# Sorting the edges of a two-layer graph network by compare-exchange on VectorE, with self loops in the list

## What was changed

- **Sorting.** `sort_edges` is gone. Each edge becomes one 30-bit key (target, a bit, source) that is read as a positive f32 number, and the keys are sorted by a bitonic network. A partition's row has M columns: 1,024 for the router, 2,048 for the graph. Odd partitions are negated by a sign, so that every comparison has the same direction. First each row is sorted: LB(LB+1)/2 exchanges for M = 2^LB. Then, seven times (j = 1 to 7), the array is turned by TensorE (four 128x128 transposes for each PSUM bank), VectorE moves the banks to SBUF with changed signs, j exchanges follow, the array is turned back and moved, and LB exchanges follow. An exchange is one minimum and one maximum over half the columns each, from one key buffer to the other. In the graph's local phase the first 36 exchanges cover 1,792 columns, all others 2,048. `MINE = Q`, so ScalarE moves nothing.
- The router's counts come from `count_edges`, the former histogram without the padding. Its pairs are stored at once (`store_pairs`); the scatters in `mix_experts` are gone.
- **Self loops.** The graph's list gets one more key per node, so there are at most 225,000 edges and 1,856 tiles in 58 turns instead of 1,760 in 55.
- **Layout.** The sorted keys are stored contiguously, unpadded. The start of each block is found by comparing with the first key of each row and, after one gathered row per block, within the row. A tile is then a slice of 130 keys, fetched by 15 indirect gathers; edges of other blocks in a slice have no effect, since their number lies outside the block.
- **a_dst.** `edge_targets` is gone. The table's row has h, a_src and a_dst (264 or 272 words), all of it is gathered, and `weigh` spreads a_dst of the self loop along its run by scans. The scores are now formed before the turn back, which carries their difference. The accumulator has no column for the maximum.
- **Finishing** loses the own row and the block of small operations.

```diff
+def sort_keys(nc, K, name, src, dst, keys, tag, own):
...
+                def exchange(view):
+                    nonlocal now, n
+                    if n:
+                        dve.wait_ge(stepped, 2 * n)
+                    low, high = view(keys[now])
+                    to_low, to_high = view(keys[1 - now])
+                    tt(to_low, low, high, ALU.min).then_inc(stepped, 1)
+                    tt(to_high, low, high, ALU.max).then_inc(stepped, 1)
+                    now, n = 1 - now, n + 1
...
+                def apart(width, step):
+                    def view(t):
+                        v = t[:, 0:width].rearrange("p (b i s) -> p b i s", i=2, s=step)
+                        return v[:, :, 0, :], v[:, :, 1, :]
+                    return view
...
+                for l in range(1, LB + 1):
+                    width = min(M, live(max(256, 1 << l)))
+                    exchange(mirrored(width, 1 << l))
+                    for k in range(l - 2, -1, -1):
+                        exchange(apart(width, 1 << k))
+                own_moves = 0
+                for j in range(1, PB + 1):
+                    for q in range(MINE):
+                        dve.wait_ge(turned, (j - 1) * 2 * Q + q + 1)
+                        (keep, turn), (o_keep, o_turn) = flips(j, across[q][:, :, :]), flips(
+                            j, columns(keys[1 - now], q))
+                        nc.vector.tensor_copy(o_keep, keep).then_inc(moved, 1)
+                        ts(o_turn, turn, -1.0, None, ALU.mult).then_inc(moved, 1)
+                        own_moves += 2
...
+                    for k in range(j - 1, -1, -1):
+                        exchange(apart(M, 1 << k))
+                    for q in range(MINE):
+                        dve.wait_ge(turned, (j - 1) * 2 * Q + Q + q + 1)
+                        nc.vector.tensor_copy(columns(keys[1 - now], q), home[q][:, :, :]).then_inc(moved, 1)
+                        own_moves += 1
...
+                    for k in range(LB - 1, -1, -1):
+                        exchange(apart(M, 1 << k))
...
+                for j in range(1, PB + 1):                                     # TensorE
+                    for there, at, banks in ((0, place_of(LB, j), across), (j, (place_of(LB, j) + 1 + j) % 2, home)):
+                        pe.wait_ge(stepped, 2 * (ahead(j) + there))
+                        for q in range(Q):
+                            for h in range(4):
+                                mm = nc.tensor.transpose(banks[q][:, h, :],
+                                                         keys[at][:, (4 * q + h) * P:(4 * q + h + 1) * P],
+                                                         K["ident"][:, :])
+                            mm.then_inc(turned, 1)
...
 def sum_messages
-                        slot[a][:, u, 0:DIM + H], None, htab,
+                        slot[a][:, u, :], None, table,
                         bass.IndirectOffsetOnAxis(ap=src[a][:, u:u + 1], axis=0)).then_inc(landed[a], 16)
...
                     if s == 0:
+                        ts(innt[:, :], cont[a][:, 0, :], 0.0, None, ALU.is_equal).then_inc(weighed, 1)
+                        ts(inn[:, :], fm[a][:, :], 0.0, None, ALU.is_equal).then_inc(weighed, 1)
                         dve.wait_ge(a_turned, k + 1)
                         for g in range(G):
+                            m = stt(out=fill[:, g, :], in0=fm[a][:, :], scalar=0.0, in1=inp[:, (G + g) * P:(G + g + 1) * P],
+                                    op0=ALU.is_lt, op1=ALU.mult)
...
                     elif s == 1:
...
+                            m = scan(ad[:, g, :], inn[:, :], fill[:, g, :], 0.0, ALU.mult, ALU.add)
...
                     elif s == 3:
...
+                            m = scan(over[:, 1, g, 1:T + 1], innt[:, :], tails[:, 1, g, :], over[:, 1, g, 0:1],
+                                     ALU.mult, ALU.add)
...
                     elif s == 5:
...
+                            m = scan(ad[:, g, :], inn[:, :], fill[:, g, :], cin[:, 1, g, T - 1:T], ALU.mult, ALU.add)
...
                     elif s == 11:
-                        dve.wait_ge(cin_turned, k + 1)
-                        dve.wait_ge(m_turned, k + 1)
-                        tt(slot[a][:, :, MC], top, mark[a][:, :, 1:2].to_broadcast([P, T, H]), ALU.mult)
+                        tt(score[:, 1, :, :], bwd[:, :, :], ad[:, :, :], ALU.add).then_inc(weighed, 1)
...
                     elif s == 13:
+                        tt(low[:, :, :], score[:, 0, :, :], score[:, 1, :, :], ALU.subtract).then_inc(weighed, 1)
...
                 def turn_back(k):                                              # TensorE
-                    pe.wait_ge(weighed, k * STEPS + 9)
+                    pe.wait_ge(weighed, k * STEPS + 17)
+                        mm = nc.tensor.transpose(backp[:, g * P:(g + 1) * P], low[:, g, :], K["ident"][:, :])
...
-                        if u == HEAD + 11:
+                        if u == HEAD + 15:
                             turn_back(k)
...
 def finish_attention
-                    nc.vector.tensor_tensor(heads(sums[h][:, :, :]), heads(acc[:, bass.ds(n * 2, 2), 0:DIM]),
-                                            wide(0, n * 2), ALU.mult)
-                    link(nc.vector.tensor_tensor(heads(t[h][:, :, :]), heads(hr[s][:, :, :]), wide(1, n * 2),
-                                                 ALU.mult))
-                    link(nc.vector.tensor_tensor(t[h][:, :, :], t[h][:, :, :], sums[h][:, :, :], ALU.add))
+                    link(nc.vector.tensor_tensor(heads(t[h][:, :, :]), heads(acc[:, bass.ds(n * 2, 2), 0:DIM]),
+                                                 wide(n * 2), ALU.mult))
...
 def gnn_two_layers
-        sort_edges(nc, K, "sr", router[0, :], router[1, :], rcols, False, rstart, rcount, rpairs, placed=placed)
+        count_edges(nc, K, "rh", router[1, :], rstart, rcount)
+            sort_keys(nc, K, "rk", router[0, :], router[1, :], keys, KEY, False)
+            store_pairs(nc, "rp", keys[settled(rcols)], rpairs)
...
+        most = (E + NB * P + NB * (P - 1)) // P
+        tiles = -(-most // (2 * SPAN)) * (2 * SPAN)
...
+            sort_keys(nc, K, "sk", a["src"], a["dst"], keys, KEY | 1 << NODE_BITS, True)
+            edge_layout(nc, K, "el", keys[settled(slots)], cols, sorted_keys, lay)
```

More of the change, by code:

```diff
@@ new lines, in _ @@
+                for t in keys:
+                    link(nc.vector.memset(bits(t), END))
+                dve.wait_ge(numbered, 2)
+                link(ts(rowno[:, :], rowno[:, :], 1, None, ALU.bitwise_and))
+                link(nc.vector.tensor_copy(sign[:, :], rowno[:, :]))
+                link(ts(sign[:, :], sign[:, :], -2.0, 1.0, ALU.mult, ALU.add))
+                if own:
+                    link(ts(head[:, :], node[:, :], shift, KEY, ALU.logical_shift_left, ALU.bitwise_or))
+                    link(tt(bits(keys[0])[:, edges:edges + NB], head[:, :], node[:, :], ALU.bitwise_or))
@@ L374, in _ @@
-                with loop(act, 0, N // 2 - 1) as i:
-                    for h in range(2):
-                        copy_turned(h, i * 2 + h + 2)
+                for j in range(1, PB + 1):
+                    o = keys[1 - place_of(LB, j)]
+                    for q in range(MINE, Q):
+                        act.wait_ge(turned, (j - 1) * 2 * Q + q + 1)
+                        (keep, turn), (o_keep, o_turn) = flips(j, across[q][:, :, :]), flips(j, columns(o, q))
+                        nc.scalar.copy(o_keep, keep)
+                        nc.scalar.mul(o_turn, turn, -1.0).then_inc(moved_act, 1)
+                    o = keys[1 - (place_of(LB, j) + 1 + j) % 2]
+                    for q in range(MINE, Q):
+                        act.wait_ge(turned, (j - 1) * 2 * Q + Q + q + 1)
+                        nc.scalar.copy(columns(o, q), home[q][:, :, :]).then_inc(moved_act, 1)
@@ new lines, in _ @@
+                link(nc.vector.tensor_copy(spread[:, :], keys[:, 0:1].to_broadcast([P, P])))
+                dve.sem_inc(spread_ready, 1)
+                dve.wait_ge(numbered, 2)
+                link(ts(bound[:, :], blockno[:, :], NODE_BITS + 1 + 7, KEY, ALU.logical_shift_left, ALU.bitwise_or))
+                limit = bound[:, 0:1].bitcast(F32)
+                dve.wait_ge(spread_turned, 1)
+                link(ts(below[:, 0:P], spreadp[:, 0, :], limit, None, ALU.is_lt))
+                link(nc.vector.tensor_reduce(row[:, :], below[:, 0:P], AX.X, ALU.add))
@@ new lines, in _ @@
+                link(ts(sizei[:, :], sizei[:, :], 7, None, ALU.arith_shift_right))
+                link(nc.vector.tensor_copy(counts[:, :], sizei[:, :]))
+                link(nc.vector.tensor_tensor_scan(ends[:, :], K["ones"][:, 0:NB], counts[:, :], 0.0, ALU.mult, ALU.add))
+                link(tt(starts[:, :], ends[:, :], counts[:, :], ALU.subtract))
+                link(stt(out=shift[:, :], in0=starts[:, :], scalar=-float(P), in1=offs[:, 0:NB], op0=ALU.mult,
+                         op1=ALU.add))
```

1048 lines of the change are left out of this document (411 added, 637 removed).

## What the kernel has to compute

```python
edge_index = jnp.stack([src, dst])
x = x + L0_gnn(layernorm(x), edge_index, ...)     # 4 heads of 64
x = x + L0_ffn(layernorm(x), ...)                 # 8 experts, dense
x = x + L1_gnn(layernorm(x), edge_index, ...)     # 8 heads of 32, layernorm on its output
x = x + L1_ffn(layernorm(x), ...)                 # router is a graph attention over 131,072 edges

def gnn(x, edge_index, W, att_src, att_dst, bias):
    loops = arange(N)                             # one self loop per node, added to the list
    src, dst = concat(edge_index[0], loops), concat(edge_index[1], loops)
    h = (x @ W).reshape(N, H, D)
    a_src, a_dst = (h * att_src).sum(-1), (h * att_dst).sum(-1)
    e = leaky_relu(a_src[src] + a_dst[dst], 0.2)
    e = exp(e - segment_max(e, dst)[dst])
    alpha = e / segment_sum(e, dst)[dst]
    return segment_sum(alpha[:, :, None] * h[src], dst) + bias
```

## The kernel as it stood

| | us |
|---|---|
| median of 2 runs | 15971.95 (15967.91 to 15976.0) |
| profiled execution | 15957.27 |
| its span | 15955.7 |

### One profiled run, no edit

The page is one execution under the profiler, slowest core; times in us unless marked ns, Lnnn a source line. Parts: engine busy times, 40 slices in busy tenths (PEclk is TensorE's granted clock), DMA queues, the critical chain, the costliest instruction groups (busy, mean ns, idle before and its releaser), DMA issues. The chain is left out here.

```text
span 15955.7 us, 187896 instructions
## 1 busy us (share of the span) xinstructions
PE 9839.7 (62%) x40917; PEld 6696.0 (42%) x40917; DVE 8819.8 (55%) x22080; ACT 3890.8 (24%) x7905; POOL 8050.4 (50%) x8209
## 2 busy tenths in 40 slices
PE   3776466666444666661999997256666606999500
PEld 3665355555422333331555554123333304666300
DVE  8888966666555666665222224467777684111145
ACT  0221011111112333430333332033333312222100
POOL 0000077777536777771444443367777604777232
PEclk9665566666666777775999998577777756999755
DMA  1000000000023444454000001144444432222115
GB/s 37 0 0 10 0 1 1 1 1 1 30 73 100 110 110 110 110 105 118 12 14 12 14 12 47 70 121 112 112 112 111 98 96 78 50 50 49 32 39 195
DMA packets 708588, 938.42 MB, mean 59 GB/s; under 512 B 309013, under 2 KB 558461, under 8 KB 705950
## 3 DMA queue, kind: packets, MB, share of 16 engines
q0 software_dynamic: 333200, 567.48, 14.7%
q1 hardware_dynamic: 375054, 368.04, 7.2%
HBM read 750.91 MB, written 196.87 MB: 59 GB/s over the span
## 5 line engine op out<-in xcount | busy, mean ns | idle before, releaser
L434 POOL DMA_INDIRECT pairs<-sgs_pair,sgs_placei x1664 | 1781.3, 1070 | 999.8 <-issue 524.2
L1049 POOL DMA_INDIRECT g1sm_slot<-htab,g1sm_src x1760 | 1739.4, 988 | 715.3 <-issue 496.3
L1049 POOL DMA_INDIRECT g0sm_slot<-htab,g0sm_src x1760 | 1740.7, 989 | 617.9 <-issue 506.5
L1148 PE MATMUL g1sm_sump<-g1sm_slot,g1sm_to 128*128 128x272 f32 x3520 | 1488.5, 555 | 727.2 <-DVE g1ac_acc L1289 716.9
L1148 PE MATMUL g0sm_sump<-g0sm_slot,g0sm_to 128*128 128x264 f32 x3520 | 1401.4, 542 | 536.9 <-DVE g0ac_acc L1289 517.8
L407 PE MATMUL sgs_placep<-sgs_run,sgs_loT 128*128 128x98 f32 x3328 | 965.7, 434 | 848.8 <-DVE sgs_prod L331 846.6
L1148 PEld LDWEIGHTS g1sm_sump<-g1sm_slot,g1sm_to 128*128 128x128 f32 x3520 | 768.6, 254 | 1387.5 <-DVE g1sm_slot L1275 674.7
L1148 PEld LDWEIGHTS g0sm_sump<-g0sm_slot,g0sm_to 128*128 128x128 f32 x3520 | 796.4, 257 | 1087.7 <-issue 632.8
L1798 POOL DMA_INDIRECT rpairs<-f_pair,f_place x1024 | 1003.2, 980 | 481.7 <-issue 399.0
L407 PEld LDWEIGHTS sgs_placep<-sgs_run,sgs_loT 128*128 128x128 f32 x3328 | 844.3, 312 | 902.5 <-DVE sgs_prod L331 877.5
L496 POOL DMA_INDIRECT f_rows<-rtab,f_idxs x1024 | 968.7, 946 | 402.9 <-issue 321.8
(11 more groups left out here) (575 smaller groups left out, 20645.2 us busy)
## 6 DMA issues: line engine op xcount, KB each, us to landing
z<-f_zs SPq DMA_DIRECT2D x100, 512.0 KB, 3.0
gs_zs<-z SPq DMA_DIRECT2D x49, 1024.0 KB, 5.5
g0sm_slot<-htab,g0sm_src POOLq DMA_INDIRECT x1760
g1sm_slot<-htab,g1sm_src POOLq DMA_INDIRECT x1760
pairs<-sgs_pair,sgs_placei POOLq DMA_INDIRECT x1664, 2.1
f_x<-x SPq DMA_DIRECT2D x50, 512.0 KB, 3.9
rpairs<-f_pair,f_place POOLq DMA_INDIRECT x1024
f_rows<-rtab,f_idxs POOLq DMA_INDIRECT x1024, 2.4
```

Of the source, the lines that this page charges most:

```text
L434: nc.gpsimd.indirect_dma_start(pairs, bass.IndirectOffsetOnAxis(ap=placei[:, h, u:u + 1], axis=0), pair[:, h, u, :], None, bounds_check=NP ...
L1049: nc.gpsimd.indirect_dma_start(slot[a][:, u, 0:DIM + H], None, htab, bass.IndirectOffsetOnAxis(ap=src[a][:, u:u + 1], axis=0)).then_inc(la ...
L1148: nc.tensor.matmul(sump[u % BANKS][:, 0:W], to[u // LOT % RING][:, u % LOT, :], slot[a][:, u, :], start=True, stop=True).then_inc(summed, 1)
```

## Timing with the edit

The edit saved 22.6% of the run time.

Two runs of the changed kernel took 12,352.1 and 12,361.2 us, the kernel before 15,967.9 and 15,976.0: a ratio of 0.7737 with a 95% interval of 0.7719 to 0.7756. The forecast was 12,390, and the time lies inside its range. The profiled execution took 12,361.2 us (span 12,359.5).

A forecast was written before the change was run, and what follows sets the result against it. It took edge placing and layout (4,028 us), POOL's gathers in the message stages and TensorE in the expert stage as bounds; -3172 - 222 - 295 - 40 + 279 - 129 = -3,579 us gave 12,390 us, range 12,230 to 12,740.

## Review

### What to carry to other kernels

Where a faster chain lets two transfers start by the same event, price the landing anew: a DMA's time in the old trace holds only beside its old neighbours. And before pricing a chain as the bound, check that no other queue already goes at its pace: here the stores did. A pipeline's latency is paid once per burst, so count the first item whole and the rest at their pitch. And look at what padding reads: 51 tiles aimed at one row cost some 24 us a stage, and a different filler in the key removes it.

### What had not been expected of the hardware

- A minimum or maximum of two f32 SBUF sources takes 1.04 ns an element and 0.16 us fixed, whether a source's words come in runs of one or of 1,024, and with one source read backwards.
- Four f32 transposes of 128x128 followed each other in 0.85 us at a granted clock of 1.00 and of 0.50 alike.
- 256 KB from SBUF landed in 2.5 us from POOL's queue with nothing beside it, in 3.7 when a load of the same size began with it, and in 2.2 from ScalarE's queue with a load about 1.0 us behind it.
- Indirect gathers of one row by all partitions ran the 16 DMA engines at a share of 1.00 for 85 GB/s at the end of layer 0's messages, spread ones at 0.38 for 113.
- Indirect gathers that POOL started in the first 0.3 us of a VectorE product with both sources in SBUF were up to 0.26 us longer; behind an addition with one source in PSUM, or beside one-source operations of 0.2 us, none was.
